# Order of transposes and copies in the attention slots without products

## The edit

In a slot without products (60 to 64 of each layer) TensorE makes the third bank's two transposes right behind the first eight, and then all ten weighing steps; before, the first four weighing steps stood ahead of the last two transposes. ScalarE, after the first exponential, goes copy, exponential, copy, exponential, copy; before it went exponential, copy, exponential, copy, copy. Nothing that is computed differs.

```diff
                     if b == 3 and cur and group + CTX < GROUPS:
                         pe.wait_ge(chi_out, group + CTX + 1)
                         pe.wait_ge(clo_out, group + CTX + 1)
+                if not todo:
+                    turn_probs(2)
+                    weigh(0)
+                    weigh(1)
+                    weigh(2)
+                    return
                 weigh(0)
                 turn_probs(2)
                 weigh(1)
...
                     act.wait_ge(ct_turned, group + CTX + 1)
                     act.wait_ge(tiled, 4 * (group + 1))
                     context_hi(nc, ctx, pO, group + CTX)
+                if not todo:
+                    probs_out(0)
+                    exps(1)
+                    probs_out(1)
+                    exps(2)
+                    probs_out(2)
+                    return
                 produced(3)
                 exps(1)
                 produced(4)
```

## The program it belongs to

```python
q = (x @ Wq).reshape(B, N, HEADS, DIM_HEAD).transpose(0, 2, 1, 3)   # 16 heads of 64
k = (context @ Wk).reshape(B, M, HEADS, DIM_HEAD).transpose(0, 2, 1, 3)
v = (context @ Wv).reshape(B, M, HEADS, DIM_HEAD).transpose(0, 2, 1, 3)
sim = jnp.einsum('bhid,bhjd->bhij', q, k) * scale
attn = jax.nn.softmax(sim, axis=-1)
out = jnp.einsum('bhij,bhjd->bhid', attn, v)
out = out.transpose(0, 2, 1, 3).reshape(B, N, INNER)
return out @ Wo + bo
...
x = x + jnp.tanh(g_xattn[0]) * _L0_xattn_ref(_layernorm(x, axis=-1), ctx_1024, ...)
x = x + jnp.tanh(g_ffn[0]) * _L0_ffn_ref(_layernorm(x, axis=-1), ...)
x = x + jnp.tanh(g_xattn[1]) * _L1_xattn_ref(_layernorm(x, axis=-1), ctx_1024, mask_BxS2_bf1, ...)
x = x + jnp.tanh(g_ffn[1]) * _L1_ffn_ref(_layernorm(x, axis=-1), ...)
```

## Baseline

| | us |
|---|---|
| median of 3 runs | 1606.85 (1605.63 to 1610.71) |
| the profiled execution, its time | 1606.41 |
| its span | 1604.8 |
| PE busy | 1447.1 (90%) |
| DVE busy | 1089.5 (68%) |
| ACT busy | 903.2 (56%) |
| POOL busy | 624.0 (39%) |
| granted clock of PE, mean | 0.968 |

### Its profile

The page is one execution under the profiler, slowest core; times in us unless marked ns, Lnnn a source line. Parts: engine busy times, 40 slices in busy tenths (PEclk is TensorE's granted clock), DMA queues, the critical chain, the costliest instruction groups (busy, mean ns, idle before and its releaser), DMA issues. The chain is left out here.

```text
span 1604.8 us, 27395 instructions
## 1 busy us (share of the span) xinstructions
PE 1447.1 (90%) x9094; PEld 1200.3 (75%) x9094; DVE 1089.5 (68%) x2356; ACT 903.2 (56%) x1903; POOL 624.0 (39%) x747
## 2 busy tenths in 40 slices
PE   6999999999999986559798999898999999977996
PEld 5888888888888874229777878787878787766884
DVE  5676676776777776898655757575656665773886
ACT  3666666666666653660155656565656565545662
POOL 1233434334334333840113333333334342445885
PEclk9999999999999999899999999999999999998998
DMA  8554444444444422100064444444444444320111
GB/s 253 178 157 134 141 153 131 159 130 154 136 151 130 146 80 69 30 0 0 18 192 136 131 139 132 131 130 133 133 135 133 134 128 134 100 64 1 33 33 40
DMA packets 198330, 182.27 MB, mean 114 GB/s; under 512 B 14145, under 2 KB 195393, under 8 KB 198209
## 3 DMA queue, kind: packets, MB, share of 16 engines
q1 hardware_dynamic: 197632, 180.60, 35.8%
q10 hardware_dynamic: 576, 0.13, 0.0%
HBM read 95.43 MB, written 84.93 MB: 112 GB/s over the span
## 5 line engine op out<-in xcount | busy, mean ns | idle before, releaser
L898 POOL TENSOR_TENSOR PN<-E,RC 128x512 f32<-128x512 f32 (+1 forms) x384 | 336.7, 906 | 584.7 <-DVE RC L856 583.7
L810 DVE TENSOR_REDUCE MX<-pS 128x6 f32<-128x462 f32 (+1 forms) x384 | 222.2, 579 | 260.2 <-PE pS L573 260.2
L608 PE MATMUL pO<-work,PT 128*128 128x128 f32 (+1 forms) x2560 | 331.7, 277 | 29.1 <-ACT PT L705 29.1
L656 ACT ACTIVATE G<-pP 128x308 f32<-128x308 f32 (+1 forms) x488 | 209.0, 429 | 244.3 <-PE pP L514 244.1
L608 PEld LDWEIGHTS pO<-work,PT 128*128 128x128 f32 (+1 forms) x2560 | 309.4, 192 | 37.3 <-issue 35.4
L573 PE MATMUL pS<-G,XT 128*128 128x462 f32 (+1 forms) x768 | 324.4, 507 | 0.0
L696 ACT ACTIVATE E<-E 128x462 f32<-128x462 f32 (+1 forms) x384 | 209.6, 546 | 152.5 <-DVE E L820 144.6
L512 PE MATMUL pP<-Chi,Ahi 128*128 128x308 f32 x496 | 240.5, 485 | 1.4 <-ACT G L656 1.2
L820 DVE TENSOR_TENSOR E<-pS,MX 128x462 f32<-128x462 f32 (+1 forms) x384 | 223.7, 582 | 9.1 <-issue 0.2
L705 ACT ACTIVATE PT<-pT 128x512 f32<-128x512 f32 (+1 forms) x384 | 201.0, 523 | 49.7 <-PE pT L593 49.7
L593 PE MATMUL pT<-ident,PN 128*128 128x128 f32 (+1 forms) x1280 | 202.6, 277 | 27.5 <-POOL PN L898 27.5
(11 more groups left out here) (194 smaller groups left out, 1960.3 us busy)
## 6 DMA issues: line engine op xcount, KB each, us to landing
values<-ST SPq DMA_DIRECT2D x256, 256.0 KB
work<-values SPq DMA_DIRECT2D x512, 128.0 KB
values<-ST SPq DMA_DIRECT2D x64, 208.0 KB
work<-values SPq DMA_DIRECT2D x128, 104.0 KB
C<-in_ctx SPq DMA_DIRECT2D x32, 154.0 KB
out<-s_O SPq DMA_DIRECT2D x16, 256.0 KB, 2.3
work<-in_L_xattn_Wq SPq DMA_DIRECT2D x2, 512.0 KB, 7.4
work<-in_L_xattn_Wkv SPq DMA_DIRECT2D x2, 512.0 KB, 7.8
```

Of the source, the lines that this page charges most:

```text
L608: last = nc.tensor.matmul(pO[:, 0:CH], PT[0:rows, c, :], V[(t - 1) % VRING][0:rows, tile, CH * hh:CH * hh + CH], start=c == 0, stop=c == C ...
L656: return nc.scalar.activation(G[0:live, g % 2, :, head, :], bank[0:live, 0:KEYCOLS].rearrange("p (b k) -> p b k", k=KEYS), ACT.Copy)
L810: nc.vector.tensor_reduce(MX[:, h0:h1], pS[u][:, 0:(h1 - h0) * KEYS].rearrange("p (h k) -> p h k", k=KEYS), X_AXIS, ALU.max).then_inc(max_ ...
L898: nc.gpsimd.tensor_tensor(out, e, scale, ALU.mult).then_inc(prob_ready, 1)
```

## Expected

The prediction took TensorE's order, not VectorE's work, to set the pace. Slots 60 and 61 gave 4.7 us, with slot 62 5.5, less 0.2 to 0.3 per layer, net 5.0: 1602.0 us, range 1600.2 to 1604.6.

## On the chip

New time over old: 0.9964, so close to no change.

| | before | after |
|---|---|---|
| median of 12 runs each, us | 1608.22 (1605.63 to 1610.71) | 1602.16 (1596.89 to 1606.52) |
| ratio, 95% interval | | 0.9964 (0.9953 to 0.9976) |
| span of the profiled execution, us | 1604.8 | 1599.1 |
| granted clock of PE, mean | 0.968 | 0.968 |

The ratio says 0.36% faster, about 5.8 us, with an interval of 3.9 to 7.6 us. The kernel is faster beyond its noise; the interval begins at a gain of 0.24%.

The account below looks back on a forecast made before the run.

Parts of the forecast that it names:

- the ring: In the last five slots of each attention stage: scores, VectorE's maximum and shift, ScalarE, TensorE's weighing, then the next scores.
- TensorE's order setting the pace: In these slots TensorE's order, not VectorE's work, sets the pace; VectorE sat idle 1.54 us for the next slot's scores.
- The gain per slot: Second copy takes the first's old place; six remaining weighing steps start at 600.28 instead of 601.46, saving 1.18 us per slot.
- Where the gain is passed on: Slots 60 and 61, both layers: 4.7 us; slot 62 to 63: nothing in the first layer, 0.76 us in the second.
- The loss in the drained slot: Slot 64: weighing steps stand behind transposes that wait for GpSimd's third piece; 0.2 to 0.3 us lost per layer.
- The sum: Whole kernel: 5.5 us gained in slots 60 to 62, less slot 64's loss, net 5.0 us, just at 0.3% (4.8 us).
- The larger chance: Whole kernel: chance 0.53 for a change within 0.3%, against 0.43 for faster by over 0.3%.
- The feared slowdown: ScalarE, waiting for a late transpose, holds back second and third exponentials by 1 us in eight slots: 1610 us; chance 0.04.

## Looking back

### Why the prediction was right, and where it was off

**The main cause.** The kernel became 0.36% faster (ratio 0.9964, interval 0.9953 to 0.9976) because ScalarE copies the first two transposed banks ahead of the second and third exponentials in the slots without products (a slot is the work on one batch element; they are slots 60 to 64 of each of the two attention layers). TensorE's ten weighing steps wait for these copies, the next slot's scores stand behind the steps, and VectorE was idle 1.54 us for the scores behind each of slots 60 and 61. With ScalarE's order alone changed and TensorE's left as it was, the kernel had the ratio 0.9959 (0.9943 to 0.9975) and slots 60 and 61 took 6.24 us, as with the whole change, against 7.41 before; with TensorE's order alone it had 0.9997 (0.9984 to 1.001) and slots of 7.30 us.

**What sets the pace: right in the ring, wrong in one name.** The prediction said that the copies, then the weighing, then the next scores hold back VectorE, which was idle and did not set the pace itself. It summed this up as TensorE's order setting the pace. The order that mattered was ScalarE's: TensorE's new order alone shortened a slot by 0.11 us of the 1.17. The idle 1.54 us ahead of VectorE's first maximum was the room. The change used 1.17 us of it and left 0.37, so VectorE's own work did not become the limit in slots 60 and 61.

**The gain per slot: right in size, 1.18 us predicted and 1.17 measured.** The prediction said that the second copy takes over the place that the first one had, and that the last six weighing steps follow it. It does take it over: 1.71 us after the first exponential. What carries the gain is thus the second copy as much as the first. With only the first moved, a slot gained 0.40 us.

**Where the gain is passed on: right.** Slots 60 and 61 in both layers were to give 4.7 us; with the change in those two slots alone the tails of the two layers, each from VectorE's first maximum of slot 60 to the last residual, shrank by 4.72 us together. Slot 62 was to give nothing in the first layer, whose VectorE has no idle time ahead of slot 63, and 0.76 in the second; it gave 0.02 and 0.84 us. The idle time counts from the end of the reciprocal ahead of it, and without a wait the maximum starts 0.08 us before that end (618.75, where the reciprocal ran from 618.58 to 618.83), which makes the 0.76 into 0.84.

**The loss in the drained slot: too large.** The prediction took off 0.2 to 0.3 us per layer for slot 64, which only finishes the last element, because all weighing steps now stand behind the last transposes. From slot 63 to the last residual the kernel lost 0.06 us in the first layer and 0.12 in the second. Against the kernel with ScalarE's order alone the losses are 0.06 and 0.20 us. In these traces that is all that TensorE's half brings once ScalarE's half is there; the timed ratios, 0.9964 with it and 0.9959 without, do not tell the two kernels apart.

**The sum.** The prediction added 4.7 us for slots 60 and 61 and 0.76 for slot 62 and took off 0.5 for the drained slots: 5.0 us. The two tails lost 5.37 us in the trace (4.69 and 0.86 less 0.18), and the timed runs say 5.8 us (3.9 to 7.6). The remainder between trace and times is within the interval. The forecast time of 1602.0 us met the measured 1602.16, but that is partly luck: the median of before moved from 1606.85 (3 runs) to 1608.22 (12 runs). The larger chance was put on a change within 0.3%, and the measured ratio falls on the other side of that line by 0.06%; a sum of 5.0 us against a line of 4.8 could not say which.

**The feared slowdown: did not occur.** ScalarE, waiting in order for a transpose, was to hold back the later exponentials. They stayed where they were: the second 1.22 us after the first and the third 2.19 us, before and after.

**What the prediction left out.** With a quicker slot 63 TensorE waits longer for GpSimd's first piece of slot 64, 1.54 us and not 0.58 in the second layer, and in some such places its clock fell. With the change in slots 62 to 64 alone the drained slot's weighing took 3.5 to 4.0 us and not 2.4 in three tails of four, and the kernel was slower than before (1.0017, interval 1.0003 to 1.0031); that the clock accounts for all of this is not shown. With ScalarE's order alone the wait was 1.61 us in both layers and the clock stayed at 1.00, so what decides on the fall stays open. With the whole change the profiled execution met it in slot 63 of the first layer, where the weighing is off the critical path. The timeline and two windows of it, granted clock third from the end:

```profile
618.62 4.02 PE L608 MATMUL pO<-work,PT 128*128 128x128 f32 x20
```

```profile
618.00:618.60 0.60, 0.60 (x6) 0.51 (x6) 0.57 (x3) 0.60 (x3) 0.24 (x1) 1.00 0.00 0
618.60:619.40 0.80, 0.80 (x6) 0.80 (x5) 0.35 (x1) 0.80 (x3) 0.00 (x0) 0.52 0.00 0
...
621.00:621.80 0.80, 0.80 (x5) 0.80 (x5) 0.25 (x1) 0.00 (x0) 0.45 (x1) 0.50 0.00 0
```

It cost nothing there: slot 64's first transposes started at 622.57, 1.22 us after GpSimd began its pieces for them (621.35), and in the second layer, where the clock stayed at 1.00, the distance was 1.22 us too. How often the whole change meets it in slot 64, where it would cost 1.6 us, was not measured.

### What to carry to other kernels

When an in-order engine serves two consumers, ask for each of its instructions which of them the ring waits for, and let a ready copy run in the gap in which the next exponential's input is still being made. Here that reordering gave 1.17 us per slot, and regrouping the waiting engine's own work, by itself, gave 0.11. Multiply the gain only by those slots in which the next engine showed idle time, and test a two-sided edit by its sides: one of the two here brought nothing that could be measured on top of the other.

### What the runs showed of the hardware

- TensorE's clock fell in places where its idle pieces were 1.43 to 1.54 us and then 0.41 us, with nothing but four to six transposes between and behind them: the granted clock went from 1.00 to 0.50, and twenty matmul instructions took 3.5 to 4.0 us where they take 2.4. The traces have eleven places with waits of 1.43 to 1.61 us and then 0.41, and the clock fell in four. All four are among the eight in which all ten transposes run ahead of the weighing; none is among the three, with waits of up to 1.61 us, in which only ScalarE's order was changed and weighing began behind eight transposes. Eleven places are too few to make a rule of that. The Trainium skill, "TensorE: Matmul & The Clock Gate", section "What's actually happening", says that a gate passes only part of the array's clock pulses, by how busy the array has been recently; the granted clock of 0.50 in these windows agrees with its half rate.
- What a copy releases does not start at the same distance from it: transposes began 0.63 us after the start of the 128x512 copy, weighing steps 0.73 us. No run shows why the one is 0.1 us quicker.
